# A decoder's last stage: quantisation intermediates in PSUM, work moved from VectorE to ScalarE, extra TensorE products in its waits

**Profiler page.** One profiled execution on the slowest core, in us unless ns is written; L12 is line 12 of the kernel. 1 busy time (PEld: TensorE's weight loads), 2 busy tenths in 40 slices (PEclk: granted clock), 3 DMA queues, 4 the chain that ended last, 5 costly groups with the idle time before them and its releaser, 6 DMA issues. The chain is left out here.

```text
span 3477.2 us, 97864 instructions
## 1 busy us (share of the span) xinstructions
PE 3171.6 (91%) x27203; PEld 2330.7 (67%) x27357; DVE 2570.1 (74%) x8326; ACT 2244.4 (65%) x8816; POOL 1567.5 (45%) x2572
## 2 busy tenths in 40 slices
PE   7999999899999999999999986879979999967776
PEld 4666666688888888888888864657756666644443
DVE  7888888577777777777777761126657888879997
ACT  6888888566666666666666652327758999952221
POOL 6888888312222222222222210016647777746665
PEclk9999999899999999999999998989999999977677
DMA  4000000100000000000000002220000000000000
GB/s 144 0 0 0 0 0 0 75 4 6 5 5 5 5 5 5 5 5 5 5 5 5 4 4 67 79 61 17 17 10 6 5 5 5 5 2 11 7 12 18
DMA packets 80366, 54.39 MB, mean 16 GB/s; under 512 B 24801, under 2 KB 74413, under 8 KB 80160
## 3 DMA queue, kind: packets, MB, share of 16 engines
q1 hardware_dynamic: 76192, 45.27, 4.6%
q0 software_dynamic: 4096, 8.16, 0.8%
HBM read 32.67 MB, written 20.97 MB: 15 GB/s over the span
## 5 line engine op out<-in xcount | busy, mean ns | idle before, releaser
L897 DVE COPY b_prT<-b_tr 128x512 f32<-128x512 f32 x512 | 352.2, 688 | 236.6 <-PE b_tr L789 232.3
L1155 ACT ACTIVATE b_pr<-b_sc,b_low 128x205 f32<-128x205 f32 x1024 | 430.3, 430 | 34.3 <-DVE b_low L873 34.3
L478 ACT ACTIVATE a_pr<-a_sc,a_low 128x128 f32<-128x128 f32 x1024 | 364.2, 381 | 37.2 <-POOL a_pn L522 26.3
L1212 POOL TENSOR_TENSOR b_ln_var<-b_ln_mean_var,all_eps 128x1 f32<-128x1 f32 x64 | 12.0, 187 | 756.6 <-DVE b_ln_mean_var L140 756.6
L888 DVE TENSOR_SCALAR b_pn<-b_pr,b_rec 128x205 f32<-128x205 f32 x1024 | 298.4, 334 | 54.8
L789 PE MATMUL b_tr<-all_ident,b_pn 128*128 128x128 f32 x2048 | 322.4, 280 | 5.3 <-DVE b_prT L897 3.1
L2132 ACT ACTIVATE f_pr<-f_sc,f_low 128x77 f32<-128x77 f32 x1024 | 319.1, 335 | 10.9 <-DVE f_low L2023 2.9
L513 POOL TENSOR_TENSOR a_kx<-a_qk,w_hsel 128x512 f32<-128x512 f32 x256 | 291.7, 1151 | 2.4 <-DVE a_qk L349 2.4
L789 PEld LDWEIGHTS b_tr<-all_ident,b_pn 128*128 128x128 f32 x2048 | 226.6, 140 | 86.9 <-issue 79.3
L265 PE MATMUL a_sc<-a_kx,a_qk 128*128 128x512 f32 x512 | 262.3, 594 | 11.7 <-POOL a_kx L513 9.2
L873 DVE TENSOR_REDUCE b_low<-b_sc 128x4 f32<-128x820 f32 x256 | 256.4, 1002 | 10.2 <-PE b_sc L777 10.2
(11 more groups left out here) (292 smaller groups left out, 8795.4 us busy)
## 6 DMA issues: line engine op xcount, KB each, us to landing
scratch_x<-b_zeros SPq DMA_DIRECT2D x12, 512.0 KB, 5.0
e_xr<-scratch_x SPq DMA_DIRECT2D x24, 256.0 KB, 3.0
scratch_y<-e_yr SPq DMA_DIRECT2D x24, 256.0 KB, 2.4
all_X<-in_x SPq DMA_DIRECT2D x8, 512.0 KB, 6.9
e_w<-in_e_w SPq DMA_DIRECT2D x16, 256.0 KB, 3.0
out_x<-all_X SPq DMA_DIRECT2D x8, 512.0 KB, 3.2
w_mask<-in_mask SPq DMA_DIRECT2D x1, 2464.0 KB, 9.8
b_cT<-in_ctxT SPq DMA_DIRECT2D x32, 77.0 KB, 2.0
```

The source lines that it names most:

```text
L478: op = act.activation(pr[:, u % 2, g], sc[:, u % 2, 128 * g:128 * g + 128], ACT.Exp, bias=low[:, u % 2, g:g + 1], scale=-1.0, accum_out=su ...
L897: dve.tensor_copy(prT[:, j % 2, i].rearrange("p h t q -> p (h t q)"), tr[:]).then_inc(prT_made, 1)
L1155: op = act.activation(pr[:, j % 2, g, 0:KN], sc[:, j % 2, h, KN * i:KN * i + KN], ACT.Exp, bias=low[:, j % 2, g:g + 1], scale=-1.0, accum_ ...
```

**Old kernel.**

| what | value |
|---|---|
| median of the runs (lowest to highest) | 3467.15 us (3467.04 to 3475.69) |
| profiled execution, its own time | 3479.02 us |
| span of the profile | 3477.2 us |
| DVE busy, 3200 to 3300 us and 3300 to 3400 us | 93.28 and 94.63 us |
| PE busy, the same stretches | 74.81 and 74.25 us |
| ACT busy, the same stretches | 23.14 and 22.15 us |
| POOL busy, the same stretches | 64.50 and 66.16 us |
| mean granted TensorE clock, the same stretches | 0.72 and 0.71 |

**Task.**

```python
def fp4_quant_dequant(x):
    xb = x.reshape(shape[:-1] + (shape[-1] // BLOCK, BLOCK))
    scale = jnp.max(jnp.abs(xb), axis=-1, keepdims=True) / 6.0
    scale = jnp.maximum(scale, jnp.float32(1e-12))
    xn = xb / scale
    idx = jnp.searchsorted(_MID, jnp.abs(xn))
    return (_GRID[idx] * jnp.sign(xn) * scale).reshape(shape)
def fp4_linear(x, w):
    return jnp.einsum('bsk,nk->bsn', fp4_quant_dequant(x), fp4_quant_dequant(w))
...
x = layernorm(x_in)                       # 128 features
h = silu(fp4_linear(x, w_gate)) * fp4_linear(x, w_up)     # 352 features
x_out = x_in + fp4_linear(h, w_down)
```

**Change tried.** The intermediates of a quantisation (the normalised value `v`, the block maxima `t`, and for x the `power` tile) lie in PSUM instead of SBUF. For h, the rounding constant per element (`magic`) is made by ScalarE in two activations instead of by VectorE in one instruction, and the sum with it is taken a step later. Normalisation becomes one ScalarE activation with scale and bias, for which GpSimd makes the bias in two more instructions. VectorE's order within a step is rewritten, quantising x of sequence b+2 beside h of sequence b. TensorE runs six bfloat16 products of 128x512 a step into a PSUM tile that nobody reads, and starts the products of the next sequence one step later than before. In the quantisation of the weights, the constant comes from ScalarE as well.

```diff
-    def __init__(self, mem, name, n):
-        nb = n // QB
-        self.amax = mem.sbuf(f"{name}_amax", [128, nb])
+
+    def __init__(self, mem, name, v, t, power=None):
+        n, nb = v.shape[1], t.shape[1]
+        self.v, self.t = v, t
+        self.on_act = power is None
+        self.n = 5 if self.on_act else 6
         self.scale = mem.sbuf(f"{name}_scale", [128, 2, nb])
-        self.rscale = mem.sbuf(f"{name}_rscale", [128, nb])
-        self.v = mem.sbuf(f"{name}_v", [128, n])
-        self.power = mem.sbuf(f"{name}_power", [128, n])
+        self.power = mem.sbuf(f"{name}_power", [128, n])[:] if self.on_act else power
         self.magic = mem.sbuf(f"{name}_magic", [128, 2, n])
         self.sum = mem.sbuf(f"{name}_sum", [128, 2, n])
         self.rounded = mem.sbuf(f"{name}_rounded", [128, n])
         self.q = mem.sbuf(f"{name}_q", [128, 2, n])
         self.steps = mem.sem(f"{name}_steps")
+        self.magic_done = mem.sem(f"{name}_magic_done")
+        self.sum_done = mem.sem(f"{name}_sum_done")
         self.round_done = mem.sem(f"{name}_round_done")
...
     if k == 0:
+        if due(b):
+            dve.wait_ge(f.steps, f.n * b)
+        op = dve.tensor_reduce(f.t, blocks(x), AX.X, ALU.max, apply_absolute_value=True)
+    else:
+        dve.wait_ge(f.steps, f.n * b + k)
+    if k == 1:
         if due(b - 1):
             dve.wait_ge(f.q_done, b - 1)
-        op = dve.tensor_reduce(f.amax[:], blocks(x), AX.X, ALU.max, apply_absolute_value=True)
+        op = dve.tensor_scalar(f.scale[:, p], f.t, 1.0 / 6.0, 1e-12, ALU.mult, ALU.max)
+    if k == 2:
+        op = dve.reciprocal(f.t, f.scale[:, p])
+    if k == 3:
+        if due(b):
+            dve.wait_ge(f.sum_done, b)
+        op = dve.tensor_tensor(blocks(f.v), blocks(x), per_block(f.t), ALU.mult)
+    if k == 4:
+        if f.on_act and due(b):
+            dve.wait_ge(f.magic_done, 2 * b)
+        op = dve.tensor_scalar(f.power.bitcast(U32), f.v.bitcast(U32), EXPONENT_BITS, None, ALU.bitwise_and)
+    if k == 5:
+        if due(b - 1):
+            dve.wait_ge(f.round_done, b - 1)
+        op = dve.tensor_scalar(f.magic[:, p], f.power, 1.0, FP4_MAGIC, ALU.max, ALU.mult)
+    op.then_inc(f.steps, 1)
+
+
+def fp4_magic(act, f, consts, b, p):
+
+    act.wait_ge(f.steps, f.n * b + f.n)
+    if due(b - 1):
+        act.wait_ge(f.round_done, b - 1)
+    act.activation(f.magic[:, p], f.power, ACT.Relu, bias=consts.magic[:, 0:1], scale=FP4_MAGIC)\
+        .then_inc(f.magic_done, 1)
+    act.wait_ge(f.magic_done, 2 * b + 1)
+    act.activation(f.magic[:, p], f.magic[:, p], ACT.Identity, bias=consts.magic[:, 1:2]).then_inc(f.magic_done, 1)
+
+
+def fp4_sum(dve, f, b, p):
+
+    if due(b - 1):
+        dve.wait_ge(f.round_done, b - 1)
+    if f.on_act:
+        dve.wait_ge(f.magic_done, 2 * b + 2)
     else:
-        dve.wait_ge(f.steps, FP4_STEPS * b + k)
-    if k == 1:
-        op = dve.tensor_scalar(f.scale[:, p], f.amax[:], 1.0 / 6.0, 1e-12, ALU.mult, ALU.max)
-    if k == 2:
-        op = dve.reciprocal(f.rscale[:], f.scale[:, p])
-    if k == 3:
-        op = dve.tensor_tensor(blocks(f.v[:]), blocks(x), per_block(f.rscale[:]), ALU.mult)
-    if k == 4:
-        op = dve.tensor_scalar(f.power[:].bitcast(U32), f.v[:].bitcast(U32), EXPONENT_BITS, None, ALU.bitwise_and)
-    if k == 5:
-        op = dve.tensor_scalar(f.magic[:, p], f.power[:], 1.0, FP4_MAGIC, ALU.max, ALU.mult)
-    if k == 6:
-        op = dve.scalar_tensor_tensor(out=f.sum[:, p], in0=f.v[:], scalar=FP4_SHRINK, in1=f.magic[:, p],
-                                      op0=ALU.mult, op1=ALU.add)
-    op.then_inc(f.steps, 1)
+        dve.wait_ge(f.steps, f.n * b + f.n)
+    dve.scalar_tensor_tensor(out=f.sum[:, p], in0=f.v, scalar=FP4_SHRINK, in1=f.magic[:, p], op0=ALU.mult,
+                             op1=ALU.add).then_inc(f.sum_done, 1)
 def fp4_round(eng, f, b, p, q_read):
     if due(b):
         eng.wait_ge(f.q_done, b)
-    eng.wait_ge(f.steps, FP4_STEPS * b + FP4_STEPS)
+    eng.wait_ge(f.sum_done, b + 1)
...
-        pm = mem.psum("pm", [128, 512])
-        pg = mem.psum("pg", [128, 2, 512])
+        pt = mem.psum("pt", [128, 512])
+        pm, ph = pt[:, 384:512], pt[:, 0:384]
+        pg = mem.psum("pg", [128, 512])
         pu = mem.psum("pu", [128, 2, 512])
-        ph = mem.psum("ph", [128, 512])
         py = mem.psum("py", [128, 512])
+        idle = mem.psum("idle", [128, 512])
+        idle_in = mem.sbuf("idle_in", [128, 512], BF16)
+        idle_set = mem.sem("idle_set")
...
-        fx, fh = Fp4Buffers(mem, "fx", D), Fp4Buffers(mem, "fh", GI)
+        pfx = mem.psum("pfx", [128, 512])
+        pfh = mem.psum("pfh", [128, 512])
+        fh = Fp4Buffers(mem, "fh", pfh[:, 0:GI], pfh[:, GI:GI + GI // QB])
+        fx = Fp4Buffers(mem, "fx", pfx[:, 0:D], pfx[:, 2 * D:2 * D + D // QB], pfx[:, D:2 * D])
         ln = NormBuffers(mem, "ln")
+        shift = mem.sbuf("shift", [128, 2])
+        minus_mean = mem.sbuf("minus_mean", [128, 2])
+        shift_done = mem.sem("shift_done")
...
+                def keep_busy(n):
+
+                    for _ in range(n):
+                        pe.matmul(idle[:], consts.ident_bf[:], idle_in[:], start=True, stop=True)
+
                 def up(b, p):
                     pe.wait_ge(fx.q_done, b + 1)
                     if due(b):
                         pe.wait_ge(xT_copied, b)
-                    pe.transpose(pm[:, 0:128], fx.q[:, p], consts.ident[:]).then_inc(xT_made, 1)
+                    pe.transpose(pm, fx.q[:, p], consts.ident[:]).then_inc(xT_made, 1)
+                    keep_busy(1)
                     if due(b - 1):
                         pe.wait_ge(h_done, b - 1)
                     pe.wait_ge(xT_copied, b + 1)
-                    pe.matmul(pg[:, p, 0:GI], xT[:], wT[:, 0], start=True, stop=True)
+                    if due(b):
+                        pe.wait_ge(gated_done, b)
+                    pe.matmul(pg[:, 0:GI], xT[:], wT[:, 0], start=True, stop=True)
                     pe.matmul(pu[:, p, 0:GI], xT[:], wT[:, 1], start=True, stop=True).then_inc(gu_made, 1)
+                    keep_busy(3)
...
+                    keep_busy(2)
...
-                    if inside(b + 2):
-                        up(b + 2, p)
+                    if inside(b + 1):
+                        up(b + 1, 1 - p)
...
+                def normalise(b, p):
+                    if due(b - 1):
+                        act.wait_ge(fx.steps, fx.n * (b - 1) - 2)
+                    act.wait_ge(shift_done, b + 1)
+                    act.activation(ln.xn[:, p], X[:, b], ACT.Identity, bias=shift[:, p:p + 1],
+                                   scale=ln.rstd[:, p:p + 1]).then_inc(ln.xn_done, 1)
...
-                    if inside(b + 2):
-                        copy_xT(b + 2)
-                        gate(b + 2, p)
+                    if inside(b + 1):
+                        copy_xT(b + 1)
+                    if inside(b + 3):
+                        normalise(b + 3, 1 - p)
+                    if inside(b + 1):
+                        gate(b + 1, 1 - p)
+                    if inside(b):
+                        fp4_magic(act, fh, consts, b, p)
...
+                def x_step(b, p, k):
+                    if inside(b):
+                        fp4_step(dve, fx, ln.xn[:, p], b, p, k)
+
+                def h_step(b, p, k):
+                    if inside(b):
+                        fp4_step(dve, fh, h[:], b, p, k)
+
                 def step(b, p, last):
+                    if inside(b + 2):
+                        dve.wait_ge(ln.xn_done, b + 3)
+                    x_step(b + 2, p, 0)
+                    if inside(b):
+                        product(b, p)
+                    x_step(b + 2, p, 1)
+                    if inside(b):
+                        dve.wait_ge(h_done, b + 1)
+                    h_step(b, p, 0)
+                    x_step(b + 2, p, 2)
+                    if inside(b - 1):
+                        fp4_sum(dve, fh, b - 1, 1 - p)
+                    for k in range(1, 4):
+                        h_step(b, p, k)
+                        x_step(b + 2, p, k + 2)
+                    h_step(b, p, 4)
+                    if inside(b + 2):
+                        fp4_sum(dve, fx, b + 2, p)
                     if inside(b + 4):
                         norm_statistics(dve, ln, X[:, b + 4], b + 4, p)
-                    for k in range(FP4_STEPS):
-                        if k == 0 and inside(b + 3):
-                            dve.wait_ge(ln.xn_done, b + 4)
-                        if inside(b + 3):
-                            fp4_step(dve, fx, ln.xn[:, 1 - p], b + 3, 1 - p, k)
-                        if k == 0 and inside(b):
-                            dve.wait_ge(h_done, b + 1)
-                        if inside(b):
-                            fp4_step(dve, fh, h[:], b, p, k)
-                        if k == 1 and inside(b + 4):
-                            norm_moments(dve, ln, p)
```

(119 more changed lines are left out.)

**After the run.** The edit hardly moved the run time (-0.32%).

The changed kernel took 3460.69 us (median, 3458.63 to 3461.72) against 3471.53 us for the kernel before on the same chips: a ratio of 0.9968, 95% interval 0.9958 to 0.9978, about 11 us faster. The range of the prediction began at 3398 and ended at 3450 us.

The account below looks back on a forecast made before the run. VectorE was taken to bound the last stage at 5.375 us a step; 0.80 us less and 0.07 us of waits gave 4.65 us, saving 46 us over 63 steps, less 3 us for weights: 3424 us, range 3398 to 3450.

Parts of the forecast that it names:

- What leaves VectorE: Last stage, VectorE: magic (0.336 us), normalisation (0.427) and 0.50 of h's scale go; net -0.93, counted as -0.80 us a step.
- That GpSimd held the scale of h back, and PSUM frees it: Scale of h on VectorE: seems held back by GpSimd at 0.677 us; with PSUM input about 0.18, 0.50 us less.
- The base of 5.375 us: Last stage: VectorE, busy 93 to 95%, bounds the loop; its 64 products h start 5.375 us a step apart.
- The 0.07 us for other engines: Loop step: new waits from GpSimd's added instructions and a longer chain through ScalarE and TensorE add 0.07 us.
- the way to end slower: Loop: ring from magic through hT copy, down and up products, SiLU to h exceeds 5.5 us a step; slower 0.05.
- The ends of the stage: Three weights: each trades one VectorE instruction for two ScalarE ones and two handovers, 1 us more, 3 us in all.

**Why the forecast of the size was wrong.**

The forecast was 3424 us: VectorE is the bound at 5.375 us a step, 0.80 us of work leaves it, other engines take back 0.07 us, so 4.65 us a step. The measured time was 3460.69 us and the step 5.008 us.

**Main cause.** The work that left VectorE landed in a ring through ScalarE and TensorE, a closed chain of waits from one step to the next, which is now the bound: SiLU, the two magic activations, the hT copies, the down products, the transpose of x, its copy, the up products, and SiLU again, 5.02 us in the timeline, of which magic holds 1.1 us. VectorE needs only 4.30 us a step and idles for the rest. With one of the two magic activations left out, which gives other values of h but leaves VectorE's work as it was, the step fell from 5.008 to 4.556 us and the time to 3431.04 us. With magic put back on VectorE the kernel took 3444.64 us, although VectorE had more to do (4.49 us a step).

**What leaves VectorE: right in kind, nearly in size.** The scale of h went from 677 to 170 ns (0.50 us forecast, 0.507 measured), magic and the normalisation went away, and power of h rose from 335 to 524 ns; power and magic of x rose by 0.02 and 0.07 us, where 0.07 us each was forecast. From the kernel before with the unread products (5.01 us busy a step at full clock) to the change (4.30 us) VectorE lost 0.71 us; 0.80 was forecast.

**That GpSimd held the scale of h back, and PSUM frees it: borne out in part.** With the quantisation tiles back in SBUF, and the new order kept, other one-input instructions of VectorE met GpSimd's: power and magic of x took 730 and 777 ns instead of 239 and 285, ended with the GpSimd instruction, and the kernel took 3478.26 us, 18 us more than the change. But the scale itself stayed at 170 ns in that run. So its gain of 0.50 us, rightly sized, needs no PSUM in the new order of the work; what PSUM was worth there is that power and magic of x are not held back in its place. The Trainium skill, page "SBUF — State Buffer", section "SBUF: two separate sides", says that VectorE in a two-port mode and GpSimd share a pair of ports that the first to start holds for its whole instruction; the trace of that run agrees, 0.73 us where the same instruction took 0.24 us with PSUM operands.

**The base of 5.375 us: the first step that failed.** The mean step of the kernel before was read as VectorE's own length, and it was a mean of two kinds of step. At a granted clock of 1.00 they took 5.1 to 5.3 us with VectorE 98% busy; eleven of the 63 took 6.3 to 6.4 us, all at 0.50, and VectorE waited 11.6 us in the loop for TensorE's down products, up to 1.1 us at a time. The mean granted clock of 0.72 in the loop was the sign to look for such steps: TensorE, 75% busy in the mean, was what VectorE waited for in them. That work taken off VectorE shortens only the other steps is argued and was not tried by itself. The profiled execution, from which the 5.375 us came, took 3479.02 us, longer than any of the nine other runs (3465.92 to 3476.95 us), and the saving reckoned from it was set off against a median of 3467.15 us, 12 us lower.

**The 0.07 us for other engines: the step that cost most.** For new waits on ScalarE, TensorE and GpSimd the forecast added 0.07 us to VectorE's 4.58 us. A ring was named as the way to end slower, at over 5.5 us, but its links were not added up, and it was thought to lead through the product h; the one that binds closes from SiLU to SiLU without VectorE. One turn of it in program order is 5.02 us at full clock, so no saving on VectorE could bring the step below that; the forecast of 4.65 us was 0.36 us too low on each of 63 steps, some 23 us. GpSimd, which was to come near VectorE's length, is busy 3.52 us a step and was no bound. With the 12 us of the base and 1.5 us at the ends of the stage, this makes up the 37 us between 3424 and 3460.69 us.

**What the gain came from.** The six unread products a step gave it, a part that the forecast counted as a delay alone. Added by themselves to the kernel before, they raised the granted clock to 1.00 and gave 3462.18 us, a ratio of 0.9965 (0.9955 to 0.9975), as much as the whole change (0.9968). The change without them took 3526.05 us, 1.6% more than the kernel before, since at half clock the up products take 2.7 instead of 1.4 us within the ring: steps that were at half clock from end to end took 7.1 to 7.2 us, against 6.4 us at most in the kernel before. The Trainium skill, page "TensorE: Matmul & The Clock Gate", section "What's actually happening", says that the slow clock is the default and that activity releases it; the runs agree: from 3200 to 3400 us the granted clock was 0.71 to 0.79 without the unread products and 1.00 with them. With the clock held, the rest of the change shortened the step from 5.121 to 5.008 us, 7 us in 63 steps, of which the first product h, 4.5 us later than with the unread products alone, and the end behind the last one, 1.2 us longer, took most back.

**The ends of the stage: about right.** 3 us were added for the three weights' detour over ScalarE, 1 us each; the finished weights are now copied 5.36 and 5.57 us apart, where it was 4.25 and 4.38 us, so 1.1 to 1.2 us each. The first product h starts 3.6 us later (3119.6 to 3123.2 us), and the stretch behind the last one grew from 19.0 to 19.9 us, 4.5 us in all.

The step of 5.008 us is explained by the ring. Putting the hT copies ahead of magic gave only 4.925 us, since magic then waits for copies that need its own result of the step before, which is a second ring. What the step would be with magic on ScalarE and both rings open was not tried.

**What to carry to other kernels.**

When work moves to an engine with much idle time, walk one turn of the loop in the program order of that engine and of those it feeds, and add the links: a ring that closes within one step bounds it, however idle its engines are. Before a mean step is taken as an engine's own length, split the stretch by granted clock; where TensorE is on the path and the clock is low, products that nobody reads can be worth more than work taken away elsewhere. A saving measured in one order of the work may close another ring, so follow the new chain and not the old one.

**What the runs showed of the hardware.**

An activation of 128x352 took 580 ns on ScalarE reading SBUF (the first of magic) and 463 ns reading PSUM (SiLU), both writing SBUF; the two differ in their function too, and no run separates that. Six unread products of 128x512 in bfloat16 a step held the granted clock at 1.00 from 3130 to 3400 us, without lengthening a step that VectorE bound (5.121 us in the mean, 98% busy; 5.09 and 5.27 us at full clock without them). On VectorE the wide two-input instruction cost the same with the tile in SBUF (522 ns) as in PSUM (515 ns); what PSUM operands cost is the faster rate of the one-input instruction (power of h, 352 columns: 524 ns with its input in PSUM, 335 ns with it in SBUF, and 345 ns with it back in SBUF).
